# Attention scores of the next chunk made inside the feed-forward's second hidden layer, and the last norm moved to ScalarE in the next turn of the loop

**Profiler page.** How to read it: one execution, slowest core, us unless ns; L and a number is a source line. 1 busy time by engine, 2 the same in 40 slices (tenths; PEclk the granted TensorE clock), 3 DMA queues, 4 the chain that set the end, 5 groups by cost and what they waited for, 6 DMA issues and landing times.

```text
span 299.0 us, 4923 instructions
## 1 busy us (share of the span) xinstructions
PE 281.3 (94%) x1529; PEld 236.1 (79%) x1529; DVE 232.5 (78%) x671; ACT 177.7 (59%) x291; POOL 121.0 (40%) x164
## 2 busy tenths in 40 slices
PE   6599899999999999999999999999999999999990
PEld 2488677888888888888888888888888888778990
DVE  3576899868898689968888689968888678758754
ACT  2289444594565834595556734595556744686980
POOL 4561362325813463225723364235723334213702
PEclk9899999999999999999999999999999999999997
DMA  5994100010201020010201020010200020000011
GB/s 144 398 292 164 35 0 3 1 35 1 70 0 35 0 72 0 0 35 0 70 0 35 0 68 2 0 35 0 70 0 0 0 69 1 0 2 0 5 33 41
DMA packets 14988, 12.84 MB, mean 43 GB/s; under 512 B 992, under 2 KB 13280, under 8 KB 14976
## 3 DMA queue, kind: packets, MB, share of 16 engines
q1 hardware_dynamic: 13600, 9.45, 10.0%
q0 software_dynamic: 992, 2.90, 2.9%
q10 hardware_dynamic: 384, 0.33, 0.5%
HBM read 10.57 MB, written 2.10 MB: 42 GB/s over the span
## 4 chain that ended last, share of the span: by engine, by line
PE 75%; ACT 10%; DVE 6%; DMA 2%; POOL 2%; issue 2%; SPq 0%; DVEq 0%; POOLq 0%
PE bank L406 24%; PE bank L407 23%; PE bank L379 8%; PE bank L389 4%; PE bank L361 3%; ACT L599 3%; DMA att<-in_att_w 2%; PE bank L352 2%; PE bank L365 2%; ACT gelu_t L655 2%; PE bank L469 1%; ACT z_t L663 1%; ACT qk_t L599 1%; ACT h_hi L657 1%; PE bank L312 1%
## 5 line engine op out<-in xcount | busy, mean ns | idle before, releaser
L655 ACT ACTIVATE gelu_t<-bank,vec 128x512 f32<-128x512 f32 (+1 forms) x72 | 47.2, 655 | 52.1 <-PE bank L407 51.6
L406 PE MATMUL bank<-h_hi,ffn_hi 128*128 128x512 f32 (+1 forms) x180 | 66.3, 377 | 0.5 <-DVE h_lo L876 0.5
L407 PE MATMUL bank<-h_lo,ffn_hi 128*128 128x512 f32 (+1 forms) x180 | 64.9, 369 | 0.0
L407 PE MATMUL bank<-g_lo,ffn_hi 128*128 128x512 f32 (+1 forms) x144 | 51.9, 370 | 0.0
L406 PE MATMUL bank<-g_hi,ffn_hi 128*128 128x512 f32 (+1 forms) x144 | 51.9, 370 | 0.0
L647 ACT ACTIVATE silu_h<-bank,vec 128x512 f32<-128x512 f32 (+1 forms) x36 | 23.0, 642 | 29.0 <-PE bank L407 28.9
L406 PEld LDWEIGHTS bank<-h_hi,ffn_hi 128*128 128x128 f32 x180 | 33.9, 188 | 7.2 <-POOL h_hi L1091 0.9
L407 PEld LDWEIGHTS bank<-h_lo,ffn_hi 128*128 128x128 f32 x180 | 33.9, 188 | 4.9
L890 DVE TENSOR_TENSOR h_lo<-gelu_t,h_hi 128x512 fp32r<-128x512 f32 (+1 forms) x36 | 26.7, 759 | 12.9 <-ACT h_hi L657 12.7
L1091 POOL TENSOR_SCALAR h_hi<-silu_h 128x512 fp32r<-128x512 f32 (+1 forms) x36 | 26.1, 727 | 22.7 <-DVE silu_h L870 22.1
L406 PEld LDWEIGHTS bank<-g_hi,ffn_hi 128*128 128x128 f32 x144 | 27.1, 188 | 5.1 <-issue 0.3
(11 more groups left out here) (123 smaller groups left out, 548.8 us busy)
## 6 DMA issues: line engine op xcount, KB each, us to landing
ffn<-in_ffn_w SPq DMA_DIRECT2D x5, 512.0 KB, 8.7
ffn_hi<-in_ffn_w POOLq DMA_DIRECT2D x5, 512.0 KB, 5.6
x_res<-in_x SPq DMA_DIRECT2D x8, 256.0 KB, 2.9
x_in<-in_x SPq DMA_DIRECT2D x7, 256.0 KB, 2.8
out_x<-y_out SPq DMA_DIRECT2D x7, 256.0 KB, 2.2
att<-in_att_w SPq DMA_DIRECT2D x1, 320.0 KB, 7.4
ffn<-in_ffn_w SPq DMA_DIRECT2D x1, 256.0 KB, 9.2
ffn_hi<-in_ffn_w POOLq DMA_DIRECT2D x1, 256.0 KB, 7.2
```

The costliest lines, as they stand in the source:

```text
L406: pe.matmul(ps, ffn_hi[:, w], hi, start=start, stop=False)
L407: return pe.matmul(ps, ffn_hi[:, w], lo, start=False, stop=stop)
L655: act.activation(gelu_t[:, m, s], bank[b0 + m][:, s], ACT.Gelu, scale=col(scale + m))
```

**Starting point.**

| | before |
|---|---|
| time, median of three | 300.65 us |
| the profiled execution's own time | 300.79 us |
| its span | 299.0 us |
| PE matmul busy | 281.3 us (94%) |
| DVE busy | 232.5 us (78%) |
| ScalarE (ACT) busy | 177.7 us (59%) |
| POOL busy | 121.0 us (40%) |
| granted TensorE clock, mean of the span | 0.989 |
| chain that ended last | PE 75%, ACT 10%, DVE 6%, DMA 2%, POOL 2%, issue 2% |

**Task.**

```python
# x: 16 rows of 256 tokens, 128 wide, f32
def attn(x):                        # groups of 32 tokens, HID 256, QK 128
    normed = layernorm(x) * g + b
    v, gate = split(silu(normed @ W_h + b_h))
    qk = silu(normed @ W_qk + b_qk)
    quad_q, lin_q, quad_k, lin_k = heads(qk)          # qk * gamma[h] + beta[h]
    attn = relu(quad_q @ quad_k.T / 32 + rel_bias) ** 2   # within a group
    out = attn @ v + lin_q @ (lin_k.T @ v / n)        # linear part over the row
    return (gate * out) @ W_out + b_out + x
def ffn(x):                         # FFN 512
    h = silu(x @ w1 * s1) * (x @ w2 * s2)
    h = gelu(h @ h1 * sh1)
    h = gelu(h @ h2 * sh2)
    return h @ w3 * s3
x = x + layernorm(attn(layernorm(x)))
x = x + layernorm(ffn(layernorm(x)))
```

**Patch.**

- The three products for qk of chunk i+1 go from behind the second hidden layer to ahead of it, where the first gate block was; the first gate block takes their old place.
- The scores (`similarities`, `linear_scores`) run ahead of the last block of the second hidden layer, not behind the projections. The silu for qk is between the gelus of the first and second layer on ACT. The scores of the other tile go to another bank in the loop.
- z is turned between the two halves of the mix, into another bank. DVE takes its statistics there, between the two gate products; POOL makes the root and minus mean times root; ACT normalizes z in the next turn with four activations between the silus and the gelus.
- POOL makes the output of a chunk and keeps x1 one turn later, and DVE takes the x statistics two chunks ahead. The first turn is peeled on ACT and POOL, and the store order follows.

```diff
 PE, in ffn_and_attention(i, ahead):
                     first_hidden_layer(f, with_lo, WHOLE, range(2))
+                    pe.wait_ge(z_hat_set, i)
                     if ahead:
                         turn_x_hat(i + 1)
                     first_hidden_layer(f, with_lo, WHOLE, range(2, KF))
                     if ahead:
-                        pe.wait_ge(xt_hi_set, i + 2)
-                        pe.wait_ge(xt_lo_set, i + 2)
-                        project_gate(i + 1, [0])
+                        project_qk(i + 1)
                     second_hidden_layer(f, with_lo, WHOLE, range(KF - 1))
-                    if not ahead:
+                    if ahead:
+                        similarities(i + 1)
+                        linear_scores(i + 1)
+                    else:
                         turn_x1_hat(i)
                     second_hidden_layer(f, with_lo, WHOLE, [KF - 1])
                     if ahead:
-                        project_qk(i + 1)
+                        project_gate(i + 1, [0])
                     last_layer(f, range(KF - 1), with_lo)
                     if ahead:
                         project_v(i + 1, range(TILES // 2))
                         last_layer(f, [KF - 1], with_lo)
                         project_v(i + 1, range(TILES // 2, TILES))
-                        pe.wait_ge(qk_set, i + 2)
-                        turn_z(f, range(TILES), B_TOK)
-                        similarities(i + 1)
-                        linear_scores(i + 1)
                         project_gate(i + 1, [1])
+                        pe.wait_ge(z_set, f + 1)
                         turn_x1_hat(i)
-                        mix(i + 1)
+                        mix(i + 1, [0])
+                        turn_z(f, range(TILES), B_TURN)
+                        mix(i + 1, [1])
 ACT:
+            def z_normalize(f):
+                act.wait_ge(minus_mean_set, f + 1)
+                for t in range(TILES):
+                    last = act.activation(z_hat[:, t, :], bank[B_TURN][:, cols(t)], ACT.Identity,
+                                          bias=minus_mean[:, t:t + 1], scale=rstd["ffn"][:, t:t + 1])
+                last.then_inc(z_hat_set, 1)
                 silu_w1(i - 1)
+                if follows_z:
+                    z_normalize(i - 2)
                 gelus(i - 1, h1_ps, ..., blocks=range(2))
                 if ahead:
                     round_x_hat(i + 1)
                 gelus(i - 1, h1_ps, ..., blocks=range(2, KF))
+                if ahead:
+                    activations_qk(i + 1)
                 gelus(i - 1, h2_ps, ..., blocks=range(KF - 1))
-                if not ahead:
+                if ahead:
+                    weigh_other_tile(i + 1)
+                else:
                     round_x1_hat(i)
                 gelus(i - 1, h2_ps, ..., blocks=[KF - 1])
                 if ahead:
-                    activations_qk(i + 1)
+                    activations_gate(i + 1, [0])
                     scale_z(i - 1)
                     activations_v(i + 1)
-                    activations_gate(i + 1, [0])
-                    weigh_other_tile(i + 1)
                     activations_gate(i + 1, [1])
                     round_x1_hat(i)
 DVE, in step(i), f = i - 1:
-                if ahead:
-                    x_statistics(i + 1)
-                gate_mix(i)
                 gated_layer(f)
 ...
                 x1_statistics(i)
                 if ahead:
+                    quadratic_heads(i + 1)
                     x_normalize(i + 1)
                     low_gelu2(f, 0)
+                    bias_similarities(i + 1)
                     low_gelu2(f, 1)
+                    square_relu(i + 1)
+                    low_gelu2(f, 2)
+                    weigh_same_tile(i + 1)
                     x1_normalize(i)
+                    low_gelu2(f, 3)
+                    if two_ahead:
+                        x_statistics(i + 2)
+                    low_x1_hat(i)
+                    gate_mix(i + 1, [0])
+                    z_statistics(f, B_TURN)
+                    gate_mix(i + 1, [1])
 ...
-                if ahead:
-                    quadratic_heads(i + 1)
-                    z_statistics(f)
-                    bias_similarities(i + 1)
-                    square_relu(i + 1)
-                    weigh_same_tile(i + 1)
-                    z_normalize(f)
-                    low_x1_hat(i)
 POOL:
+            def root_z(f):
+                root("ffn", f)
+                after(rstd_done["ffn"], f + 1)
+                pool.tensor_tensor(mean_root[:, :], mv["ffn"][:, :, 0], rstd["ffn"][:, 0:TILES],
+                                   ALU.mult).then_inc(mean_root_set, 1)
+                after(mean_root_set, f + 1)
+                pool.tensor_scalar(minus_mean[:, :], mean_root[:, :], -1.0, None,
+                                   ALU.mult).then_inc(minus_mean_set, 1)
             def step(i, ahead, two_ahead=False, follows_z=True):
+                round_h0(i - 1)
+                if follows_z:
+                    make_out(i - 2)
+                    keep_x1(i - 1)
+                root("att", i)
                 if ahead:
-                    root_x(i + 1)
-                round_h0(i - 1)
-                root("att", i)
+                    linear_heads(i + 1)
                 root("x1", i)
                 if ahead:
                     add_b_out(i + 1)
-                    linear_heads(i + 1)
-                    root("ffn", i - 1)
-                    make_out(i - 1)
-                    keep_x1(i)
+                    if two_ahead:
+                        root_x(i + 2)
+                    root_z(i - 1)
```

More of the change, by code:

```diff
@@ L153, in build @@
         z_hat = sb("z_hat", [P, TILES, DIM])
+        mean_root = sb("mean_root", [P, TILES])
+        minus_mean = sb("minus_mean", [P, TILES])
         z_tok = x_norm
@@ L223, in build @@
         h2_ps, g2_hi_set, g2_lo_set = sem("h2_ps"), sem("g2_hi_set"), sem("g2_lo_set")
+        mean_root_set, minus_mean_set = sem("mean_root_set"), sem("minus_mean_set")
         w3_ps, z_set, z_tok_ps, z_copied, z_hat_set, out_ready = (
@@ L252, in sim_bank, with other_bank @@
             return (B_TOK, B_SAME0)[i] if isinstance(i, int) and i < 2 else B_SIM
+        def other_bank(i):
+            return B_OTHER if isinstance(i, int) and i < 2 else B_TOK
         def same_bank(i):
@@ L265, in load_x @@
             def load_x(i):
-                if not isinstance(i, int):
+                if not (isinstance(i, int) and i == 2):
                     sp.wait_ge(x_hat_set, i)
@@ L282, in _ @@
             sp.sem_inc(out_free, 16)
+            sp.sem_inc(z_hat_set, 1)
             load_residual(0)
@@ L291, in _ @@
             load_x(2)
-            with sp.Fori(1, CHUNKS - 2) as i:
+            load_residual(1)
+            load_x(3)
+            with sp.Fori(2, CHUNKS - 2) as i:
                 load_residual(i)
+                store(i - 2)
                 load_x(i + 2)
-                store(i - 1)
             load_residual(CHUNKS - 2)
+            store(CHUNKS - 4)
+            load_residual(CHUNKS - 1)
             store(CHUNKS - 3)
-            load_residual(CHUNKS - 1)
             store(CHUNKS - 2)
@@ L360, in linear_scores @@
                 for t in range(TILES):
-                    last = pe.matmul(bank[B_OTHER][:, cols(t)], head_t[:, LIN_K, cols(t)],
+                    last = pe.matmul(bank[other_bank(i)][:, cols(t)], head_t[:, LIN_K, cols(t)],
                                      head_t[:, LIN_Q, cols(t ^ 1)], start=True, stop=True)
@@ L628, in weigh_other_tile @@
                 act.wait_ge(other_ps, i + 1)
-                act.mul(other_tile, bank[B_OTHER][:, :].rearrange("p (r t q) -> p r t q", r=ROWS, t=2),
+                act.mul(other_tile, bank[other_bank(i)][:, :].rearrange("p (r t q) -> p r t q", r=ROWS, t=2),
                         1.0 / ROW).then_inc(other_set, 1)
@@ L705, in _, with step @@
             round_x1_hat(0)
-            def step(i, ahead):
+            def z_normalize(f):
[4 more added lines that the diff above has]
+                last.then_inc(z_hat_set, 1)
+            def step(i, ahead, follows_z=True):
                 silu_w1(i - 1)
+                if follows_z:
+                    z_normalize(i - 2)
                 gelus(i - 1, h1_ps, C_SH1, g1_hi, g1_hi_set, blocks=range(2))
@@ L717, in step @@
                 if ahead:
-                    activations_qk(i + 1)
+                    activations_gate(i + 1, [0])
                     scale_z(i - 1)
                     activations_v(i + 1)
-                    activations_gate(i + 1, [0])
-                    weigh_other_tile(i + 1)
                     activations_gate(i + 1, [1])
                     round_x1_hat(i)
-            with act.Fori(1, CHUNKS - 1) as i:
+            step(1, True, follows_z=False)
+            with act.Fori(2, CHUNKS - 1) as i:
                 step(i, True)
@@ L963, in _ @@
             low_x1_hat(0)
+            x_statistics(2)
```

(52 more changed lines are left out.)

**Estimate beforehand.** TensorE was taken to bound the loop, so only its gaps could pay: 300.65 us less six turns of 0.3 us (1.8 us) at the turning of z gave 298.9 us, range 297.2 to 301.9.

**Outcome.** The kernel now needs 1.0% more time.

The kernel after takes 303.89 us (303.71 to 304.23), beside 301.01 us for the kernel before: a ratio of 1.010, 95% interval 1.008 to 1.012. It is 2.9 us slower, where 298.9 us was forecast, 1.8 us less than the 300.65 us that the forecast started from.

The account below looks back on a forecast made before the run.

Parts of the forecast that it names:

- That TensorE bounds the loop and only its gaps can pay: In the loop: TensorE busy 34.84 of 35.00 us, its matmuls unchanged in number and shape, so only gaps between them can pay.
- The gain, forecast at 1.8 us: At the turning of z: the wait of about 0.3 us before the transposes goes, in six turns 1.8 us.
- What is added lies off TensorE: Added work falls on ScalarE and GpSimd; GpSimd's root of z (1.02 us) and two products end near 111.5, like x's root.
- the sum: Whole kernel: 300.65 us less 1.8 us gives 298.9 us, with no term for the moved output.
- The way to the slower side that the prediction named: First hidden layer: z's statistics, root and products end 1 us late, low halves delay TensorE; 304.9 us; slower given 0.18.
- ScalarE's 24 us of added work: Two table loads of 1.28 us and queries' silu make second layer's first gelu 0.6 us late; last layer unaffected.

**Why the prediction was wrong.**

**The main cause.** The change made the kernel 2.9 us slower (303.89 us against 301.01, ratio 1.010, interval 1.008 to 1.012) because it puts GpSimd's making of the output, an addition of two 128x512 tiles in SBUF, right behind the rounding of h0 (the input of the first hidden layer), on top of VectorE's last low half of h0 (what the rounding leaves over). That subtraction, which also reads two tiles in SBUF, took 1.77 us there instead of 0.69. TensorE needs this low half within the next microsecond, and x_hat, which VectorE makes next, soon after. With the output and the copy of x1 behind it held back until x_hat was written, and nothing else changed, the kernel took 298.42 us; with the two moved to this place in the kernel before, and nothing else of the change but the order of loads and stores that goes with it, that one went from 301.43 to 306.19 us. The first gives back 5.5 us (the two times are from different rounds), the second costs 4.8 us. How much of this is the copy's own wasn't measured; on VectorE it added 0.29 us a turn to x_hat, beside the 1.08 us of the low half.

**That TensorE bounds the loop and only its gaps can pay** held. TensorE does the same 1,529 matmuls in both kernels, at a granted clock of 1.00 in the loop; what the change cost came as new gaps between them.

**The gain, forecast at 1.8 us** (the wait at the turning of z, six times 0.3 us), was there, and was forecast at half its size. From the start of the second hidden layer to the end of the turn TensorE took 19.51 to 19.55 us before and, with the output held back, 18.92 to 18.95 us: 0.31 us less at the turning of z, as forecast, and 0.25 us less within the scores, whose three groups started 1.03 and 1.00 us apart before and 0.89 and 0.89 us apart after. TensorE had waited there for GpSimd's heads of the linear part and for a moment behind them, gaps that the prediction didn't look for. The first turn of the loop, which in the new kernel neither makes an output nor normalizes z, shows this gain nearly bare: 35.21 us before, 34.66 us after. Without the collision the kernel takes 298.42 us, close to the 298.9 us that were forecast, but in part by luck: that is 3.0 us under the kernel before in the same round, not 1.8, and it comes of other terms. About 3.5 us were gained from the second hidden layer to the end of the turn in six turns (0.55 + 5 x 0.6), and about 0.7 us given back in the first hidden layer in five, where the turns 2 to 6 took 8.69 to 8.90 us instead of 8.66 to 8.69.

**"What is added lies off TensorE"** is the step that failed. It priced what the change adds on ScalarE and GpSimd, and left out the moved output: the sum put it at nothing and gave no reason. On GpSimd itself it is as long as it was, 1.27 us before and 1.28 us after. Its cost is the 1.08 us that it adds to VectorE's operation beside it, and its new place stood in the diff, in the line below the rounding of h0. In the kernel before the output ran beside a subtraction that reads a PSUM bank (0.68 us) and beside statistics (0.86 us), which it didn't slow. Before, this low half ended at 116.72 us and its product started at 117.61. A product that waits for it starts 0.15 us behind its end (118.46 and 118.61 us in the kernel after), so there were 0.74 us to spare, and of the 1.08 us TensorE lost 0.34 there. It lost more behind it, since x_hat, itself 0.29 us longer beside the copy of x1, the attention's statistics and the low halves of the first gelu come next on VectorE: 0.23 us before x_hat is turned, 0.12 us in the second hidden layer, and 0.05 to 0.08 us more behind each of these waits. Together, turns 2 to 6 of the loop are 34.28 us long on average with the collision and 33.37 us without it: 0.9 us a turn.

In the trace of the kernel after, GpSimd began 0.07 us earlier and ended at 117.90 us, and VectorE's subtraction, 0.69 us alone, ended at 118.46 us, 0.56 us behind it; the operations with one operand in PSUM kept their times. The Trainium skill has this rule. The page "SBUF — State Buffer", section "Who interferes with whom", says that a VectorE instruction with two SBUF inputs contends with a GpSimd instruction that reads SBUF, that one with at most one such input and outside the two-port modes doesn't, and that the shared ports are an exclusive lock; for the two-port modes it says that whoever issues first has them for the whole instruction. The traces agree, also in that an operation waits for the other to end.

The kernel before had such a collision already, in each of the first six turns, and it could be read from its trace. GpSimd's addition of the output bias (`x_norm_b`) ran on top of the first low half of the second gelu:

```profile
128.16 2.08 DVE L890 TENSOR_TENSOR h_lo<-gelu_t,h_hi 128x512 fp32r<-128x512 f32 x2 [0.96 <-ACT h_hi L657]
...
127.81 1.29 POOL L1076 TENSOR_TENSOR x_norm_b<-x_norm,bout 128x512 f32<-128x512 f32 x1
```

The first of the two subtractions took 1.48 us of the 2.08, the second 0.68. The last layer needs this low half 2 us later, and no product of TensorE came late for it: the same collision costs nothing where there is time to spare.

**The way to the slower side that the prediction named** was the right place by the wrong mechanism. It had the root of z and its two products end 1 us late ahead of the rounding, at 304.9 us. They let the rounding start 0.25 us late. That costs TensorE at most 0.15 us at the third product of the first hidden layer and 0.08 us behind it; with the two products moved behind the first rounding the kernel still took 303.69 us, and with this edit on top of the held-back output 298.43 us, as without it.

**ScalarE's 24 us of added work** cost nothing that these runs show, as forecast: the kernel of 298.42 us has all of it. The first gelu of the second layer starts 18.59 us into the turn there and started 17.74 us into it before, 0.85 us later where 0.6 was forecast, and TensorE doesn't wait for it.

The turns account for 2.2 us of the 2.9 us (0.55 us less in the first, 0.47 us more in each of the next five, 0.42 us more in the seventh). The rest lies ahead of the loop in these two profiled executions: the first turn began at 40.07 us before and at 40.67 us after. It began between 39.50 and 41.11 us in the four other kernels, of which three have the prologue of the kernel after, so this isn't put down to the change.

**What to carry to other kernels.**

Moving an operation on GpSimd moves what it blocks on VectorE: for each moved GpSimd operation that reads SBUF, look at what VectorE runs at the new place, and whether it reads two SBUF tiles there, at what slack. When VectorE's list is ordered so that each result is just in time for TensorE, a delay is passed down the list and shows at one product after another: here TensorE lost 0.9 us a turn of the 1.4 us (1.08 and 0.29) that VectorE's two operations grew by. One wait that lets GpSimd begin behind the tight part and beside VectorE's PSUM readers took the kernel from 303.89 to 298.42 us. Gaps on TensorE are read from the distances between starts, not from its busy share, which was 94% in both kernels.

**What the runs showed of the hardware.**

- A VectorE subtraction of two 128x512 f32 tiles in SBUF took 0.69 us alone and 1.77 us when GpSimd had begun an addition of two SBUF tiles 0.07 us earlier. It waited and wasn't merely slowed: in the six profiled kernels, each 128x512 subtraction of two SBUF tiles that took more than 0.75 us had begun 0.06 to 1.42 us behind a 128x512 operation of GpSimd, and ended 0.53 to 0.56 us behind the end of that one, whatever the overlap. That holds beside GpSimd's additions of two SBUF tiles and beside its copy and its rounding of one.
- The other way round GpSimd is lengthened, and an operation with one input in PSUM is spared. In the kernel with the output held back, GpSimd's addition of two SBUF tiles at 129.27 us (`x_norm_b`, 1.29 us in the kernel before) began 0.17 us behind a low half of VectorE and took 1.66 us; VectorE's operation on a PSUM bank at 129.88 us (`sim_b`) took 0.69 us beside it; the low half at 130.49 us took 0.99 us and ended 0.55 us behind GpSimd.
- VectorE's normalization of x_hat from SBUF (one tensor input) took 1.40 us for its four operations beside GpSimd's copy of x1, and 1.11 us without: the first of the four took 0.64 us and the other three 0.34 each. So an operation with a single SBUF tensor isn't always safe either. The copy itself took 0.81 us instead of 0.62, but it began under the last low half, so which of the two VectorE operations lengthened it isn't shown.
- TensorE lost a further 0.08 us each time that a product had to wait: the product behind a late one starts 0.30 to 0.32 us after it, where others start 0.23 us apart.
